# Narrow attentions with 32-row score matmuls, more GpSimd work and written-out loops

## What was changed

- The scores of group g use only the 32 partitions (rows of the array) that hold its four heads. GpSimd therefore writes one masked key tile for all four groups instead of four; the mask has four columns instead of 16. The matmuls of groups 0 and 1, and of 2 and 3, are issued in pairs, and in the self-attention the causal additions follow the pair.
- Scores have three buffers instead of two; the probabilities and their half-precision pieces have one for each of the four groups. The buffers for the products with the values go from two to one.
- GpSimd takes from VectorE the sum of the rotated halves, the division by the softmax sum, and two of the steps that split the values; ScalarE copies the values to SBUF in f32 first.
- In the cross-attention the values' bias and the output bias become one tile, made once in `keys_block`, that GpSimd adds to x; two bias matmuls and a copy of the context for each batch go.
- The order of the work within a step changes, the result is added to x one step later (20 steps instead of 19), and the steps are written out instead of looped.

Of the steps' bodies the diff shows only the new ones, since the old ones stand above.

```diff
-def walk(eng, n, lo, hi, body):
-    assert lo % 2 == 0 and (hi - lo) % 2 == 0
-    for t in range(lo):
-        body(t, t % 2)
-    with eng.Fori(lo // 2, hi // 2) as r:
-        body(2 * r, 0)
-        body(2 * r + 1, 1)
-    for t in range(hi, n):
-        body(t, t % 2)
...
+            pe.wait_ge(s.bvb, 1)
+            pe.wait_ge(s.folded, 8)
+            pe.matmul(pF[0][:, 0, :], bv_rows[:, :], m.wo1[:, :], start=True, stop=False)
+            pe.matmul(pF[0][:, 0, :], m.ones[0:1, 0:128], m.bo1[:, :], start=False, stop=True).then_inc(s.bias, 1)
...
+            act.wait_ge(s.bias, 1)
+            act.activation(m.cross_bias[:, :], pF[0][:, 0, :], ACT.Copy).then_inc(s.biasc, 1)
...
+            dve.tensor_copy(bv_rows[:, :], m.vec[:, BVX:BVX + 1].broadcast_to([128, 128])).then_inc(s.bvb, 1)
...
-        kmask = sb("kmask", [128, 2, H, K])
-        vx = sb("vx", [128, 2, H, W], BF16)
-        vr = sb("vr", [128, H, DK])
-        cur = sb("cur", [128, 2, 2, C2])
-        prob = sb("prob", [128, 2, HG, 128])
-        p1, p2 = sb("p1", [128, 2, HG, 128], F16), sb("p2", [128, 2, HG, 128], F16)
+        kmask = sb("kmask", [128, 2, HG, K])
+        vx = sb("vx", [128, 3, H, W], BF16)
+        vf, vr = sb("vf", [128, 2, H, DK]), sb("vr", [128, H, DK])
+        prob = sb("prob", [128, NG, HG, K])
+        p1, p2 = sb("p1", [128, NG, HG, 128], F16), sb("p2", [128, NG, HG, 128], F16)
         mx = sb("mx", [128, 2, HG])
         rec = sb("rec", [128, H])
-        att, attT = sb("att", [128, 128]), sb("attT", [128, 128])
-        pS = [pb(f"pS{i}", [128, HG, 128]) for i in range(2)]
+        raw, att, attT = sb("raw", [128, 128]), sb("att", [128, 128]), sb("attT", [128, 128])
+        pS = [pb(f"pS{i}", [128, 512]) for i in range(3)]
         pT = [pb(f"pT{i}", [128, HG, 128]) for i in range(2)]
-        pO = [pb(f"pO{i}", [128, 512]) for i in range(2)]
-        pP, pX = pb("pP", [128, 4, 128]), pb("pX", [128, 4, 128])
-        XT, Y, V, AT = range(4)
-        SC = lambda g: pS[g % 2][:, :, :].rearrange("p a b -> p (a b)")[:, 0:HG * K].rearrange("p (a b) -> p a b", a=HG)
-        O = [po[:, 0:H * W].rearrange("p (h w) -> p h w", h=H) for po in pO]
+        pP, pX, pO = pb("pP", [128, 4, 128]), pb("pX", [128, 4, 128]), pb("pO", [128, 512])
+        XT, V, AT = range(3)
+        SC = lambda v: pS[v % 3][:, 0:HG * K].rearrange("p (a b) -> p a b", a=HG)
+        O = pO[:, 0:H * W].rearrange("p (h w) -> p h w", h=H)
+        Y = pX[:, 3, :]
         heads = lambda x: x.rearrange("p (h w) -> p h w", h=H)
-        N = B + 3
-        LO, HI = 4, 14
+        N = B + 4
         @block.tensor
...
+            def scores(b, j):
+                if j == 0:
+                    wait(pe, s.q, b + 1)
+                    wait(pe, s.km, b + 1)
+                for g in (2 * j, 2 * j + 1):
+                    v, rows = 4 * b + g, slice(32 * g, 32 * g + 32)
+                    wait(pe, s.ex, v - 2)
+                    ins = pe.matmul(SC(v), qk[rows, b % 2, 0, :], kmask[rows, b % 2, :, :], start=True, stop=cross)
+                    if cross:
                         ins.then_inc(s.sc, 1)
...
+                if not cross:
+                    for g in (2 * j, 2 * j + 1):
+                        pe.matmul(SC(4 * b + g), m.ident16[:, :], m.causal[:, :, :], start=False, stop=True).then_inc(s.sc, 1)
+            def turn(b, j):
+                for g in (2 * j, 2 * j + 1):
+                    wait(pe, s.ex, 4 * b + g + 1)
+                    wait(pe, s.ptc, 4 * b + g - 1)
+                    for i in range(HG):
+                        ins = pe.transpose(pT[g % 2][0:K, i, :], prob[:, g, i, :], m.ident[:, :])
+                    ins.then_inc(s.pt, 1)
+            def weigh(b, j):
+                for g in (2 * j, 2 * j + 1):
+                    wait(pe, s.ptc, 4 * b + g + 1)
+                    if g == 0:
+                        wait(pe, s.vx, b + 1)
+                        wait(pe, s.red, 2 * b)
+                    for i in range(HG):
+                        h = HG * g + i
+                        pe.matmul(O[:, h, :], p1[0:K, g, i, :], vx[0:K, b % 3, h, :], start=True, stop=False)
+                        ins = pe.matmul(O[:, h, :], p2[0:K, g, i, :], vx[0:K, b % 3, h, :], start=False, stop=True)
+                    ins.then_inc(s.pv, 1)
+            pe.wait_ge(s.xn, 1)
+            pe.transpose(pX[:, XT, :], xn[:, 0, :], m.ident[:, :]).then_inc(s.xt, 1)
+            for t in range(N):
+                b, c = t - 1, t - 2
+                if valid(b):
+                    scores(b, 0)
+                if valid(t):
+                    wait(pe, s.xtc, t + 1)
+                    if cross:
+                        wait(pe, s.q, t)
+                        pe.matmul(pP[:, 0, :], m.wq1[:, :], xnT[:, t % 2, :], start=True, stop=True).then_inc(s.proj, 1)
+                    else:
+                        wait(pe, s.rope, 2 * t)
+                        for i in range(4):
+                            ins = pe.matmul(pP[:, i, :], m.wqk[:, i, :], xnT[:, t % 2, :], start=True, stop=True)
+                        ins.then_inc(s.proj, 1)
+                    wait(pe, s.otc, t - 3)
+                    wait(pe, s.res, t - 3)
+                    pe.matmul(pX[0:K, V, :], m.ck[:, 0, t, :] if cross else xnT[:, t % 2, :], wv[:, :],
+                              start=True, stop=True).then_inc(s.vp, 1)
+                if valid(c):
+                    turn(c, 1)
+                    weigh(c, 0)
+                if valid(b):
+                    scores(b, 1)
+                wait(pe, s.vf, min(t + 1, B))
+                wait(pe, s.res, t - 3)
+                if valid(t - 3):
+                    wait(pe, s.nrm, t - 2)
+                    pe.transpose(pX[:, AT, :], att[:, :], m.ident[:, :]).then_inc(s.ot, 1)
+                if valid(t + 1):
+                    wait(pe, s.xn, t + 2)
+                    pe.transpose(pX[:, XT, :], xn[:, (t + 1) % 2, :], m.ident[:, :]).then_inc(s.xt, 1)
+                if valid(b):
+                    turn(b, 0)
+                if valid(c):
+                    weigh(c, 1)
+                if valid(t - 3):
+                    wait(pe, s.otc, t - 2)
+                    wait(pe, s.xtc, min(t + 2, B))
+                    pe.matmul(Y, attT[:, :], wo[:, :], start=True, stop=True).then_inc(s.y, 1)
         @block.vector
         def _(dve):
+            def top(b, g):
+                v = 4 * b + g
+                wait(dve, s.sc, v + 1)
+                wait(dve, s.ex, v - 1)
+                dve.tensor_reduce(mx[:, v % 2, :], SC(v), AX.X, ALU.max, negate=True).then_inc(s.mx, 1)
+            def keep(b, g):
+                v = 4 * b + g
+                wait(dve, s.pt1, v + 1)
+                wait(dve, s.pv, v - 3)
+                dve.scalar_tensor_tensor(out=p2[0:K, g, :, :], in0=pT[g % 2][0:K, :, :], scalar=PSCALE,
+                                         in1=p1[0:K, g, :, :], op0=ALU.mult, op1=ALU.subtract).then_inc(s.ptc, 1)
             normalise(dve, m, xn[:, 0, :], 0).then_inc(s.xn, 1)
...
+            dve.memset(vx[:, :, :, W - 1:W], 1.0).then_inc(s.ones, 1)
+            for t in range(N):
+                b, c = t - 1, t - 2
+                if t == B:
                     dve.wait_ge(s.stats, AHEAD)
...
+                if valid(t - 3):
+                    wait(dve, s.pv, 4 * (t - 2))
+                    wait(dve, s.nrm, t - 3)
+                    dve.reciprocal(rec[:, :], O[:, :, W - 1]).then_inc(s.red, 1)
+                    dve.tensor_reduce(heads(raw[:, :]), O[:, :, 0:3 * DK].rearrange("p h (j w) -> p h w j", j=3), AX.X,
+                                      ALU.add).then_inc(s.red, 1)
+                if valid(t - 4):
+                    wait(dve, s.y, t - 3)
+                    if cross:
+                        wait(dve, s.yb, t - 3)
+                    dve.tensor_tensor(m.x[:, t - 4, :], m.x[:, t - 4, :], Y, ALU.add).then_inc(s.res, 1)
+                if valid(b):
+                    top(b, 0)
+                if valid(t + 1):
+                    wait(dve, s.xt, t)
+                    normalise(dve, m, xn[:, (t + 1) % 2, :], t + 1).then_inc(s.xn, 1)
+                if valid(b):
+                    top(b, 1)
+                if valid(t) and not cross:
+                    wait(dve, s.proj, t + 1)
+                    wait(dve, s.q, t)
+                    dve.tensor_tensor(rot[:, 0, :, :], pP[:, 0:2, :], m.rope[:, 0, :, :], ALU.mult).then_inc(s.rope, 1)
+                    dve.tensor_tensor(rot[:, 1, :, :], pP[:, 2:4, :], m.rope[:, 1, :, :], ALU.mult).then_inc(s.rope, 1)
+                if t == 0 and not cross:
                     first_stats(dve, m, 4, B)
...
+                if valid(c):
+                    keep(c, 2)
+                    keep(c, 3)
+                if t == 1:
+                    for step in range(2):
+                        scale_step(dve, m, B // 2 if cross else 4, B, step)
+                if valid(b):
+                    top(b, 2)
```

(183 more changed lines are left out.)

66 lines of the change are left out of this document (removed).

## What the kernel has to compute

```python
x = x + _L0_attn_ref(_layernorm(x, axis=-1), L0_attn_Wq, L0_attn_Wk, L0_attn_Wv, L0_attn_Wo)      # changed
x = x + _L0_xattn_ref(_layernorm(x, axis=-1), ctx_1024, ctx_1024, ...)                            # 16 heads of 64
x = x + _L0_ffn_ref(...)
x = x + _L1_attn_ref(...)                                                                         # linear scan
x = x + _L1_xattn_ref(_layernorm(x, axis=-1), ctx_1024, ctx_1024, L1_xattn_Wq, ...)               # changed
x = x + _L1_ffn_ref(...)                                                                          # slots and experts

# _L0_attn_ref, d_k = 8
Q, K, V = split_heads(x @ Wq), split_heads(x @ Wk), split_heads(x @ Wv)
Q, K = _rope(Q), _rope(K)
scores = jnp.einsum('bhqd,bhkd->bhqk', Q, K) / jnp.sqrt(jnp.float32(d_k))
scores = jnp.where(causal[None, None], scores, -jnp.inf)
attn = jax.nn.softmax(scores, axis=-1)
out = jnp.einsum('bhqk,bhkd->bhqd', attn, V)
return out.transpose(0, 2, 1, 3).reshape(B, S, D) @ Wo

# _L1_xattn_ref: q = queries @ Wq + bq, k = keys @ Wk + bk, v = values @ Wv + bv,
# the same softmax without rotation and causal mask, out @ Wo + bo
```

## The kernel as it stood

| | us |
|---|---|
| median of 3 executions (lowest to highest) | 797.43 (796.88 to 797.96) |
| the profiled execution: its own time | 795.59 |
| its span | 793.8 |
| PE busy | 689.0 (87%) |
| DVE busy | 526.5 (66%) |
| ACT busy | 428.1 (54%) |
| POOL busy | 196.5 (25%) |

### Profiler output for the unedited kernel

How to read it: one execution, slowest core, us unless ns; L and a number is a source line. 1 busy time by engine, 2 the same in 40 slices (tenths; PEclk the granted TensorE clock), 3 DMA queues, 4 the chain that set the end, 5 groups by cost and what they waited for, 6 DMA issues and landing times. The chain is left out here.

```text
span 793.8 us, 14959 instructions
## 1 busy us (share of the span) xinstructions
PE 689.0 (87%) x4462; PEld 481.7 (61%) x4462; DVE 526.5 (66%) x1429; ACT 428.1 (54%) x1400; POOL 196.5 (25%) x262
## 2 busy tenths in 40 slices
PE   3899999979859999997727599999868998999998
PEld 2566666657426666665524367777645764867788
DVE  5988888883655777775588777878858871221222
ACT  1677777755213544445534378888736776243320
POOL 3444444510011212223221434353302220000000
PEclk9999999988988999999969689999979999999999
DMA  7100000000033561633200000000020000010101
GB/s 220 47 1 1 0 0 0 2 1 1 1 101 101 138 184 52 191 103 91 65 0 1 0 1 2 1 0 0 1 81 1 1 1 14 27 54 26 40 0 54
DMA packets 55705, 31.85 MB, mean 40 GB/s; under 512 B 1772, under 2 KB 53989, under 8 KB 55653
## 3 DMA queue, kind: packets, MB, share of 16 engines
q1 hardware_dynamic: 54933, 30.69, 13.6%
q10 hardware_dynamic: 720, 0.52, 0.2%
HBM read 20.07 MB, written 11.14 MB: 39 GB/s over the span
## 5 line engine op out<-in xcount | busy, mean ns | idle before, releaser
L871 ACT ACTIVATE wide_prob<-wide_pS,wide_mx 128x77 f32<-128x77 f32 x256 | 61.2, 356 | 84.9 <-DVE wide_mx L805 84.9
L619 ACT ACTIVATE self_prob<-self_pS,self_mx 128x128 f32<-128x128 f32 x256 | 73.1, 371 | 22.6 <-DVE self_mx L521 22.3
L573 POOL TENSOR_TENSOR self_kmask<-self_qk,headmask_s 128x512 f32<-128x512 f32 x64 | 66.0, 1062 | 77.5 <-DVE self_qk L517 77.5
L1309 DVE TENSOR_TENSOR eo<-ex_pE,b 64x512 f32 (+1 forms) x32 | 22.0, 688 | 90.3 <-PE ex_pE L1276 90.1
L861 POOL TENSOR_TENSOR wide_prob<-wide_prob,wide_rec 128x385 f32<-128x385 f32 (+1 forms) x48 | 41.8, 873 | 150.6 <-DVE wide_rec L812 150.6
L421 PE MATMUL self_pS<-self_kmask,self_qk 128*128 128x512 f32 x128 | 69.5, 625 | 2.8 <-POOL self_kmask L573 2.1
L1291 ACT ACTIVATE ex_hT<-ex_pH,ex_b 128x512 f32<-128x512 f32 x64 | 41.5, 688 | 54.8 <-DVE ex_b L1302 41.4
L619 ACT ACTIVATE cross_prob<-cross_pS,cross_mx 128x77 f32<-128x77 f32 x256 | 62.6, 336 | 10.5 <-DVE cross_mx L521 9.5
L758 PE MATMUL wide_pX<-wide_mixed,wide_probT 128*128 128x128 f32 (+1 forms) x320 | 46.4, 285 | 20.5 <-ACT wide_probT L879 12.0
L758 PEld LDWEIGHTS wide_pX<-wide_mixed,wide_probT 128*128 128x128 f32 (+1 forms) x320 | 42.5, 195 | 32.5 <-ACT wide_probT L879 11.5
L1276 PEld LDWEIGHTS ex_pE<-w,ex_hT 128*128 128x128 f32 x512 | 58.3, 192 | 3.3 <-issue 3.3
(11 more groups left out here) (238 smaller groups left out, 1591.5 us busy)
## 6 DMA issues: line engine op xcount, KB each, us to landing
wide_mixed<-wide_mixed_hbm SPq DMA_DIRECT2D x16, 576.0 KB, 4.3
wide_mixed_hbm<-wide_made SPq DMA_DIRECT2D x7, 616.0 KB
w<-in_L_ffn_w_dram SPq DMA_DIRECT2D x16, 256.0 KB, 2.8
x<-in_x_dram SPq DMA_DIRECT2D x4, 256.0 KB, 4.5
out_dram<-cb_res SPq DMA_DIRECT2D x4, 256.0 KB, 2.3
wide_mixed<-wide_mixed_hbm SPq DMA_DIRECT2D x16, 40.0 KB, 4.4
ctx_raw<-in_ctx_dram SPq DMA_DIRECT2D x1, 616.0 KB
wide_mixed_hbm<-wide_made SPq DMA_DIRECT2D x1, 608.0 KB
```

The lines of the kernel that those rows point to most:

```text
L573: pool.tensor_tensor(kmask[:, p, own, :], k.unsqueeze(1).broadcast_to([128, HG, K]), m.headmask[:, own].unsqueeze(2).broadcast_to([128, HG ...
L619: ins = act.activation(prob[:, g % 2, i, 0:K], SC(g)[:, i, :], ACT.Exp, bias=mx[:, g % 2, i:i + 1])
L871: ins = act.activation(prob[:, t % 2, C2 * h:C2 * h + C2], SC(g)[:, j, :], ACT.Exp, bias=mx[:, t % 2, h:h + 1])
```

## Timing with the edit

New time over old: 1.0495, so slower.

The changed kernel takes 836.93 us (median of 4, 835.73 to 838.18), against 797.69 us of the kernel before on the same chip: 1.0495 times as long, 95% interval 1.0476 to 1.0513. The profiled execution has a span of 834.8 us, against 793.8.

What follows compares the result with a forecast made beforehand. TensorE was taken to bound both attentions before, ScalarE after. Savings of 22 us (self) and 8 us (cross), in all 30 us, less some 3 us for filling and draining, gave 770 us, range 755 to 788 us.

Steps and rivals of the forecast that it cites:

- TensorE bounds both attentions before: Both narrow attentions, kernel before: TensorE busy for 69.2 of 71.5 us in self-attention, 64.9 of 69.0 in cross-attention, full clock.
- The paired score matmuls overlap: Scores of both attentions: pairs run side by side, saving 2.1 and 1.5 us, leaving TensorE about 7.0 and 5.0 us.
- A step takes the busy time of the fullest engine and a tenth: Each self and cross batch: ScalarE's floor of 7.2 and 6.7 us plus a tenth, 8.0 and 7.4 us.
- Filling and draining cost 3 us: Pipeline's start and end: one step longer, it gives back some 3 us of the gain.
- The way to slower: Both attentions: pairs don't overlap, longer GpSimd chain and single products buffer add waits, about 805 us; slower 0.06.
- The clock was taken as full throughout: TensorE in both attentions: batch times were reckoned from rows measured at the full clock; no fall was forecast.
- The gain that was expected from less TensorE work: Both attentions: 1.4 us less for each of 16 self batches, 0.5 for each of 16 cross batches, in all 30 us.

## Looking back

### Why the prediction was wrong

**The main cause of the slowdown is the order of VectorE's operations within a step.** The change issues them in pairs: both half-precision pieces, then both maxima, and three operations for older batches before the first maxima of the next step. Each piece waits for ScalarE, and each first maxima of a pair holds ScalarE up, so that the two engines hand one chain to and fro and a self step takes 10.3 us, although ScalarE is busy for only 102 of the 161 us from the first to the last score matmul, and VectorE for 108. With the same operations and nothing moved but four of VectorE's (called the mended order from here on: reciprocal, sum and addition to x into the gap between two pieces, the maxima of group 2 ahead of a piece), the kernel took 791.96 us instead of 836.93, 0.991 times the kernel before (0.9881 to 0.994). The two attentions, each from first to last score matmul, took 277.2 us before, 303.1 after the change and 260.3 in the mended order.

- *TensorE bounds both attentions before.* Borne out: busy for 97% of the self-attention's middle and 94% of the cross-attention's. In the kernel before one group's maxima and another's piece alternate; from 70 to 141.5 us ScalarE waited 6.1 us for maxima, no wait over 0.5 us. The changed kernel, from 70 to 150 us, has 27.8 us of them, the longest 2.1, and the mended order in the same window 13.8. Before, changed (two lines), mended:

```profile
ACT self_prob L619 <- DVE self_mx L521: 6.1, 18, 0.5
```

```profile
ACT self_prob L600 <- DVE self_mx L483: 27.8, 16, 2.1
DVE self_p L489 <- ACT self_p L607: 25.5, 31, 1.2
```

```profile
ACT self_prob L606 <- DVE self_mx L483: 13.8, 11, 1.4
```

- *The paired score matmuls overlap, so TensorE needs 7.0 and 5.0 us a batch.* The overlap is right: a pair took 1.13 us, one full-row matmul 1.02. It bought nothing here: with the full rows put back (each score is then the sum over four heads, with the other work the same) the kernel took 836.01 us. The two times are too low: even in the mended order TensorE was busy for 7.8 and 7.5 us a step (121.9 and 117.0 us in some 15.6 steps), in the cross-attention at a clock of 0.71.
- *A step takes the busy time of the fullest engine and a tenth: 8.0 and 7.4 us.* **This step failed.** Measured are 10.3 and 9.1 us (160.9 and 142.2 us over some 15.6 steps, between the first and the last score matmul). ScalarE's busy time is near the forecast or below it (6.6 and 6.1 us a step, for 7.2 and 6.7); what failed is the allowance for waits, 0.8 and 0.7 us a step, which was set at a tenth without a row behind it and measured 3.7 and 3.0. The waits follow from the order and could have been added up: piece, piece, maxima, exponential. In the mended order a self step at the full clock takes 8.2 us, near the forecast.
- *Filling and draining cost 3 us.* They cost more: the stretches behind the two attentions grew by 8.1 and 7.2 us. The row scale as one block ahead of the last batches' finishing work is 5.1 us of it (831.82 us with the block spread; in that trace the stretch behind the cross-attention is 4.6 us shorter). With the four operations moved the two stretches were still 6.7 and 6.9 us longer than before, 13.6 us for the 3 forecast, which is about half of what kept that kernel above 770 us. The rest, with the new bias tile among it, was not tried.
- *The way to slower: pairs that don't overlap, a longer chain through GpSimd, one buffer of products.* Slower it was, but not so. The pairs overlap, and the moves in VectorE's order alone won the time back with GpSimd's share and the single buffer left as they are. The single buffer showed in the drain of the changed kernel, where TensorE waited 5.55 us for it behind the block of the row scale; from 70 to 150 us and from 490 to 590 us TensorE has no wait for it. Neither of these two, nor the written-out loops, was undone by itself.
- *The clock was taken as full throughout.* In the cross-attention it was 0.66. It looks like a cause, being the largest difference in the profile, and was none: with full rows it was 0.94, and the kernel took 836.01 us with 142.2 us of cross-attention, the same as at 0.66. It counts once the order is mended: there the full rows, at 0.93, made the cross-attention 9.6 us shorter than the quarter rows at 0.71. Clock, rows and pairing changed together in that comparison and were not separated.

The gain that was expected from less TensorE work is there in the self-attention alone, and only behind the mended order: 147.4 us with full rows, 132.5 with quarter rows. The cross-attention gives 9.6 us of these 14.9 back. The whole kernel took 795.02 us with full rows and 791.96 with quarter rows, at 0.9953 (0.9925 to 0.9982) and 0.991 (0.9881 to 0.994) times before: the intervals overlap, and a gain of 3 us is not clear of noise.

### What to carry to other kernels

When the fullest engine gets lighter, the next bound can be, as here, not the next fullest engine but the longest loop of hand-overs through the program orders: walk one step from one instruction to its next instance, across the engines, and add up durations, before taking a floor. In an in-order queue, put what another engine waits for ahead of what itself waits, and fill the gaps with work for older batches. Moving one operation can pass the wait on to a third engine: with two maxima moved and the finishing work left where it was, the kernel still took 827.94 us. A low TensorE clock beside idle TensorE time may be an effect; a run that gives TensorE more to do at the same order tells. Once the loop is gone, the clock has to be looked at again.

### What the runs showed of the hardware

TensorE's granted clock was lower with quarter-row than with full-row score matmuls, though the engine was busy for more of the time. In the cross-attention of the changed kernel it was 0.66 at 124.6 of 142.2 us busy, and with full rows, the same instructions and columns, 0.94 at 104.1 of 142.1 us; in the mended order 0.71 at 117.0 of 127.8 us, and 0.93 at 100.0 of 118.2. The Trainium skill, TensorE: Matmul & The Clock Gate, Part 1, says that the clock is throttled by default and that activity releases it; the traces here agree in so far as the clock moved when nothing but the rows of the score matmuls was changed. But busy time alone does not order them: the busier one has the lower clock, and a lower clock by itself makes the same work busy for longer. What differs within each comparison is the rows of the score matmuls, and with them the overlap of the pairs; which of the two moves the clock was not tested.
